# One layer of cross-attention and a mixture of experts: the first batch's head taken apart by blocks and batches, queries stacked by way of DRAM, and a later gate chain

## Chip, core and metric

One NeuronCore of a Trainium2 chip. The metric is the device time of one execution in microseconds, the median of three runs. TensorE (PE) multiplies, VectorE (DVE) and ScalarE (ACT) work on tiles in SBUF and PSUM, GpSimd (POOL) does slow elementwise work and issues DMAs, and SyncE (SP) issues most DMAs. The engines run side by side, each through its own list in order, and wait for one another by semaphores.

## The reference

Shapes: x is 4 x 256 x 128 (batches B, rows S, width D), the context 4 x 1601 x 128, 16 heads of 8 columns, 8 experts of 512 hidden columns. All is float32.

```python
def _L0_xattn_ref(q, k, v, mask, Wq, bq, Wk, bk, Wv, bv, Wo, bo):
    qh = _split_heads(q @ Wq + bq)
    kh = _split_heads(k @ Wk + bk)
    vh = _split_heads(v @ Wv + bv)
    scores = jnp.einsum('bhqd,bhkd->bhqk', qh, kh) / jnp.sqrt(jnp.float32(D))
    scores = scores + mask * -1000000000.0
    attn = jax.nn.softmax(scores, axis=-1)
    out = jnp.einsum('bhqk,bhkd->bhqd', attn, vh)
    out = out.transpose(0, 2, 1, 3).reshape(q.shape[0], -1, D)
    return out @ Wo + bo
...
x = x + _L0_xattn_ref(_layernorm(x, axis=-1), ctx_1024, ctx_1024, mask_Bx1xSxS2_ff0, ...)
x = x + _L0_ffn_ref(_layernorm(x, axis=-1), ...)   # top 2 of 8 experts by a normalised gate, gelu between W1 and W2
```

## The kernel before

**Slots.** A batch is worked through in 52 slots: 4 groups of 4 heads times 13 chunks of 128 keys. In a slot TensorE makes the scores of a chunk (`scores`, L665), VectorE adds the mask into a tile (`add_mask`, L1109), and ScalarE takes the exponential two slots later (`exps`, L831). In even slots TensorE also multiplies older tiles with the values (`values`, L716). VectorE and TensorE hand over through two score buffers, so TensorE is at most two slots ahead.

**Scores from bfloat16 parts.** Queries and keys are each cut into three bfloat16 parts (`qpart`, `kpart`), and the products that matter are summed in one matmul, for which the parts are stacked on partitions: `kstack` (51 rows for each of two heads) and `qstack`. The stacking is done by DMAs. For the keys SP issues 12 for each group of heads (`stack_keys`, L394). For the queries POOL issues 96 for all four batches together (L518). Three more rows hold a bound on the scores that is subtracted (`shift`, placed by `place_shift`, L403, six DMAs a batch); on the key side these rows hold ones (POOL's memsets, L461). The bound comes from the largest key (`key_extremes`, L927, and `bound`, L936).

**The head.** Ahead of slot 0 a list `before` is worked through on all engines: biases, context transposes (L580), keys (L584), normalised x and its transpose (L570), queries (L574), bound, values (L591), three mask pairs (L600). All four batches' queries are made there.

**Inside the slots.** A single PSUM bank (`misc`) serves all small steps. The lists `first_batch` and `during` give the slot of each: transposing the next batch's masks (L600, pair 3 at slot 48), the next batch's context, keys and values, and, for the batch before (offset -1), output projection (`wo`), normalisation (`xnT`, L634), gate (L638), the combination weights of the experts (`combT`, L643) and the expert biases. Expert products (`ffn_unit`: up L737, down L747) stand in slots that UP_SLOTS, MIXED_SLOTS and DOWN_SLOTS give, gelu in GELU_SLOTS. Numbers of 52 and more belong to the batch after.

**Two hand-written queues.** POOL, after its 96 query copies, adds a bias to x (L526), takes a power for the similarity norm (L529), and splits the next batch's keys (L480 cast, L485 to L492 pieces), for which it waits until VectorE's `bound` has read them. SP, in this order: next batch's masks 0 to 2, its first group of keys, the context of the batch after, the shift rows, masks 3 to 6, three more groups of keys. `stack_keys` waits for the split:

```python
def stack_keys(b, hg):
    if b > 0 or hg > 0:
        sp.wait_ge(ksplit_done, b + 1)
...
pool.wait_ge(sq_pool, 1)
nc.gpsimd.tensor_tensor(tiny[0:E, 3:4], tiny[0:E, 2:3], minus_half[0:E, 0:1], ALU.pow).then_inc(rsim_ready, 1)
...
if b + 1 < B:
    split_keys(b + 1)
    split_shift(b + 1)
```

A second form of the whole program (`exact`) stands behind a branch and does not run with this input.

Of the kernel before, what the change touches and what calls it, by code (L numbers as in the profile page):

```python
# [53 lines left out]
def layer(nc, x, ctx_kv, mask, Wq, bq, Wk, bk, Wv, bv, Wo, bo, Wp, sim, temp, W1, b1, W2, b2, out):  # L54
# [10 lines left out]
    QDMAS = 4 * len(TERMS)  # L65
# [5 lines left out]
    NT = B * TT  # L71
    FC = F // P
# [9 lines left out]
    before = [("bias", 0, 0)] + [("ctxT", 0, i) for i in range(NK4)] + [("kT", 0, i) for i in range(NK4)] + \  # L82
        [("xnT0", 0, i) for i in range(NT // 4)] + [("q", 0, i) for i in range(B * S // BANK)] + \
        [("shift", 0, 0)] + [("v", 0, i) for i in range(NK4)] + [("maskT", 0, i) for i in range(MB)]
# [4 lines left out]
                   (26, "simT", 0, 0), (28, "WpT", 0, 0), (30, "WpSim", 0, 0)]  # L89
    during = [(0, "maskT", 0, 5), (2, "maskT", 0, 6), (3, "v", 0, 1), (6, "v", 0, 2), (8, "v", 0, 3), (9, "oT", -1, 3),  # L90
              (10, "ctxT", 1, 0), (11, "onT", -1, 0), (12, "ctxT", 1, 1), (13, "wo", -1, 0), (14, "ctxT", 1, 2),
              (15, "ctxT", 1, 3), (16, "xnT", -1, 0), (17, "kT", 1, 0), (18, "gate", -1, 0), (19, "kT", 1, 1),
              (20, "oT", 0, 0), (21, "kT", 1, 2), (23, "kT", 1, 3), (26, "combT", -1, 0), (28, "b2", -1, 0),
              (32, "shift", 1, 0), (34, "oT", 0, 1), (42, "maskT", 1, 0), (44, "maskT", 1, 1), (46, "maskT", 1, 2),
# [5 lines left out]
    def by_act(step):  # L100
        return step[0] in SCALAR_KINDS
# [42 lines left out]
    values_in, given = {}, 0  # L144
    for g in range(0, B * SLOTS, 2):
        due = max(given, g - AHEAD + 1)
        ends = [n for n in range(given, due) if n % NCH == NCH - 1]
        due = ends[0] + 1 if ends else due
        values_in[g] = range(given, due)
        given = due  # L150
    values_left = range(given, B * SLOTS)


    taken_at = {g + 1: n // NCH for g, tiles in values_in.items() for n in tiles if n % NCH == NCH - 1}

    with ExitStack() as ctx:
# [99 lines left out]
        def attempt(ctx, exact):  # L256
# [6 lines left out]

            steps = list(before)
# [93 lines left out]
            def _(sp):  # L358
# [20 lines left out]
                def stack_keys(b, hg):  # L379
# [6 lines left out]
                    for kp in range(PARTS):  # L386
                        if b == 0 and hg == 0:

                            sp.wait_ge(*((kcopy_done, kp + 1) if kp < PARTS - 1 else (ksplit_done, 1)))
# [511 lines left out]
            def _(dve):  # L901
# [326 lines left out]
                for n, (kind, b, i) in enumerate(before):  # L1228
# [6 lines left out]
                    if n > 0:  # L1235
                        misc_step(n, kind, b, i)
# [81 lines left out]
```

## Time and profile before

| what | us |
|---|---|
| median of 3 runs | 475.88 (475.05 to 476.64) |
| the profiled execution | 476.47 |
| its span, first to last instruction | 474.9 |
| TensorE busy in it | 394.6 (83%) |
| VectorE busy | 368.3 (78%) |
| ScalarE busy | 309.5 (65%) |
| GpSimd busy | 122.6 (26%) |
| mean granted clock of TensorE | 0.926 |

Times in rows are microseconds from the start of the span. A row of the timeline has the start, the duration, the engine (SPq for SP's queue of issues), the line, the operation, the tile written and read, and the count; in brackets how long the engine idled ahead of it and what ended that. A row of the busy table by stretch has the stretch, its length, the busy time (and count) of PE, its weight loads, DVE, ACT and POOL, the granted clock (1.00 is 2.4 GHz, 0.50 is 1.2), the share of the DMA engines and GB/s.

### The profile page before, as it was taken

Reading aid. Unit: us, or ns where it says so; the run is one execution under the profiler, and the core shown is the slowest. Engines: PE = TensorE matmul, PEld = TensorE weight load, DVE = VectorE, ACT = ScalarE, POOL = GpSimd, SP = SyncE. Lnnn points to the kernel's source line nnn. Section 1 sums busy time; section 2 is a strip of 40 time slices with the busy share of each in tenths; the row PEclk is TensorE's granted clock in tenths of the full one; section 3 lists DMA queues with packets and bytes.
Section 4 is the critical chain, followed back from the end, with each engine's and each line's share of the span. In section 5 each row is a group of like instructions: output and inputs, shape, how many; then the busy total and the mean of one; then the engine's idle time right before and its main releaser. Section 6 shows DMA issues by size and latency. Waiting matters only on the chain.

```text
span 474.9 us, 9551 instructions
## 1 busy us (share of the span) xinstructions
PE 394.6 (83%) x3686; PEld 224.1 (47%) x3686; DVE 368.3 (78%) x590; ACT 309.5 (65%) x382; POOL 122.6 (26%) x221
## 2 busy tenths in 40 slices
PE   0816698678888979999998979999979799988793
PEld 0505233223443535654663536645635355366683
DVE  3395599889799798889875989899887898945432
ACT  1402497679677787678974796598947975963250
POOL 9269999480000018200000238000001000001000
PEclk9977589789899989999997989999989899989997
DMA  7023754934434000333340001133300000000000
GB/s 220 0 43 59 197 100 90 344 97 113 116 65 109 1 1 2 64 108 79 61 125 0 1 1 21 36 80 79 69 17 1 1 1 1 2 0 13 0 1 18
DMA packets 27698, 27.78 MB, mean 58 GB/s; under 512 B 6023, under 2 KB 21757, under 8 KB 27645
## 3 DMA queue, kind: packets, MB, share of 16 engines
q1 hardware_dynamic: 22492, 24.58, 21.2%
q0 software_dynamic: 3072, 1.59, 1.9%
q10 hardware_dynamic: 2080, 0.93, 0.8%
q8 instruction: 30, 0.49, 0.5%
q14 instruction: 24, 0.19, 0.1%
HBM read 15.04 MB, written 0.52 MB: 33 GB/s over the span
## 4 chain that ended last, share of the span: by engine, by line
PE 64%; DVE 19%; issue 7%; ACT 3%; POOL 2%; SPq 2%; DMA 1%; DVEq 0%; POOLq 0%; ACTq 0%
PE pv L716 17%; PE ffn L747 13%; PE ffn L737 10%; PE score L665 10%; DVE tiles L1109 9%; PE misc L600 3%; PE misc L584 2%; POOL kstack L461 2%; PE misc L591 2%; DVE kmax L927 1%; DVE hid L1178 1%; DMA mask_nat<-in_mask_Bx1xSxS_ff_dram 1%; SPq L394 1%; SPq L403 1%; PE score L584 1%
## 5 line engine op out<-in xcount | busy, mean ns | idle before, releaser
L1109 DVE TENSOR_TENSOR tiles<-score,maskT 128x1024 f32<-128x1024 f32 (+1 forms) x208 | 248.7, 1218 | 28.3 <-PE score L665 16.4
L831 ACT ACTIVATE tiles<-tiles 128x1024 f32<-128x1024 f32 (+1 forms) x208 | 210.2, 1052 | 26.4 <-DVE tiles L1109 24.6
L716 PE MATMUL pv<-tiles,vals 128*9 128x256 f32 (+1 forms) x1664 | 117.0, 402 | 0.1
L665 PE MATMUL score<-qstack,kstack 51*128 51x256 bf16 (+1 forms) x832 | 85.1, 289 | 10.0 <-DVE tiles L1109 9.7
L747 PE MATMUL ffn<-w,hid 128*128 128x128 f32 x512 | 67.9, 285 | 2.1 <-DVE xs L1195 1.3
L737 PE MATMUL ffn<-xn2T,w 128*128 128x256 f32 x256 | 67.8, 401 | 1.6 <-DVE hid L1178 1.5
L747 PEld LDWEIGHTS ffn<-w,hid 128*128 128x128 f32 x512 | 62.4, 196 | 8.7 <-issue 5.5
L665 PEld LDWEIGHTS score<-qstack,kstack 51*128 51x128 bf16 (+1 forms) x832 | 25.6, 97 | 76.3 <-issue 38.7
L716 PEld LDWEIGHTS pv<-tiles,vals 128*9 128x9 f32 (+1 forms) x1664 | 36.3, 92 | 49.1 <-issue 24.9
L535 POOL TENSOR_TENSOR rstd<-var_eps,minus_half 128x2 f32<-128x2 f32 x4 | 2.8, 706 | 211.9 <-DVE var_eps L1029 211.9
L518 POOL DMA_DIRECT2D qstack<-hid x96 | 52.3, 554 | 12.3 <-DVE hid L962 12.3
L737 PEld LDWEIGHTS ffn<-xn2T,w 128*128 128x128 f32 x256 | 45.9, 194 | 15.2 <-issue 6.5
L840 ACT ACTIVATE hid<-ffn,bias_cols 128x256 f32<-128x256 f32 x48 | 20.1, 470 | 37.6 <-PE ffn L737 36.4
L1195 DVE SCALAR_TENSOR_TENSOR xs<-ffn,comb,xs 128x128 f32<-128x128 f32 x64 | 22.3, 348 | 23.8 <-PE ffn L747 22.8
L851 ACT ACTIVATE hid<-hid 128x1024 f32<-128x1024 f32 x32 | 31.8, 1048 | 3.4 <-DVE hid L1178 2.8
L1178 DVE TENSOR_TENSOR hid<-ffn,bias_cols 128x512 f32<-128x512 f32 x40 | 26.9, 687 | 8.6 <-PE ffn L737 8.0
L600 PE MATMUL misc<-ident,mask_nat 128*128 128x128 f32 (+1 forms) x92 | 17.2, 312 | 11.1 <-DMA mask_nat<-in_mask_Bx1xSxS_ff_dram 8.6
L817 ACT ACTIVATE maskT<-misc 128x512 f32<-128x512 f32 (+1 forms) x25 | 14.0, 558 | 17.8 <-PE misc L600 17.8
L485 POOL TENSOR_TENSOR kT<-kT,kpart 128x128 f32<-128x128 f32 (+1 forms) x39 | 14.8, 417 | 22.6 <-DVE ub L936 22.6
L600 PEld LDWEIGHTS misc<-ident,mask_nat 128*128 128x128 f32 (+1 forms) x92 | 11.4, 155 | 17.0 <-issue 11.2
L809 ACT ACTIVATE kT<-misc,bias_cols 128x512 f32<-128x512 f32 (+1 forms) x13 | 7.8, 601 | 16.2 <-PE misc L584 16.2
L492 POOL TENSOR_TENSOR kpart<-kT,kpart 128x128 bf16<-128x128 f32 (+1 forms) x39 | 14.8, 415 | 0.2
(162 smaller groups left out, 280.1 us busy)
## 6 DMA issues: line engine op xcount, KB each, us to landing
mask_nat<-in_mask_Bx1xSxS_ff_dram SPq DMA_DIRECT2D x24, 256.0 KB, 3.4
kstack<-kpart SPq DMA_DIRECT2D x64, 75.0 KB
kstack<-kpart SPq DMA_DIRECT2D x64, 50.0 KB
ctx_nat<-in_ctx_dram SPq DMA_DIRECT2D x4, 768.0 KB
w<-in_L_ffn_W_dram SPq DMA_DIRECT2D x1, 2048.0 KB, 8.3
kstack<-kpart SPq DMA_DIRECT2D x64, 25.0 KB
qstack<-hid POOLq DMA_DIRECT2D x96, 16.0 KB, 2.3
xs<-in_x_dram ACTq DMA_DIRECT2D x1, 512.0 KB, 7.2
```

The lines of the kernel that those rows point to most:

```text
L518: pool.dma_start(qstack[row:row + times * (HD - 1) + 1:times, :, pair], qpart[qp][head * HD:(head + 1) * HD, :].rearrange("d (b s) -> d b ...
L600: last = nc.tensor.transpose(misc[0:k, at:at + P], mask_nat[:, n4 % MB, t, j * P:j * P + k], ident[:, :])
L665: last = nc.tensor.matmul(to[0:k, a * BANK + j * S:a * BANK + (j + 1) * S], kstack[rt, pair, ch * P:ch * P + k], qstack[rt, b, pair], star ...
L716: last = nc.tensor.matmul(pv[32 * j:32 * j + HD + 1, 0:S], vals[0:k, ch, 4 * hg + j, :], tiles[0:k, g % NB, at:at + S], start=(ch == 0), s ...
L737: last = nc.tensor.matmul(bank[:, j * S:(j + 1) * S], w1[:, h * HALF + e, c * P:(c + 1) * P], xn2T[:, :], start=True, stop=True)
L747: last = nc.tensor.matmul(bank[:, 0:D], hid[:, e * FC + c, part * P:(part + 1) * P], w2[:, (h * HALF + e) * FC + c, :], start=(c == 0), st ...
L831: nc.scalar.activation(tiles[0:k, g % NB, :], tiles[0:k, g % NB, :], ACT.Exp).then_inc(exp_done, 1)
L840: last = nc.scalar.activation(hid[:, c, :], ffn[(b * UNITS + place[unit]) % 2][:, j * S:(j + 1) * S], ACT.Identity, bias=bias_cols[:, k:k ...
L851: nc.scalar.activation(layer_e, layer_e, ACT.Gelu).then_inc(gelu_done, 1)
L1109: return nc.vector.tensor_tensor(tiles[0:k, buffer, :].rearrange("p (h s) -> p h s", h=4), scores[0:k, :].rearrange("p (h s) -> p h s", h= ...
L1178: nc.vector.tensor_tensor(hid[:, e * FC + 2 * part:e * FC + 2 * part + 2, :], ffn[(b * UNITS + place[unit]) % 2][:, :].rearrange("p (c s) ...
L1195: nc.vector.scalar_tensor_tensor(out=xs[:, n2, :], in0=ffn[n % 2][:, 0:D], scalar=comb[:, t, g_e:g_e + 1], in1=xs[:, n2, :], op0=ALU.mult, ...
```

## The change

In the head: the context comes in four loads with a semaphore each; x in two (first batch, then the rest); key blocks are multiplied, and cut into parts, one by one as they come; only the first batch's queries are made there. The rows of ones are made by a short memset and two DMAs. Three of the four value tiles of the first batch and the other batches' queries move into its slots (queries: transposes at slots 5 and 9, products at 11 and 13, splits on VectorE in slots 15 to 18). Query parts are written to DRAM and read back into `qstack` in another order, with all eight pairs of a head side in one DMA; those of batches 1 to 3 stand on POOL behind the similarity norm, which moves from slot 12 to 24. `place_shift` issues three DMAs in place of six. Steps of odd slots stand behind the scores and the mask addition. The normalisation, gate, key bound and expert slots move by one to six slots, and all second halves of up products in the first half of the experts go to ScalarE (DVE_FROM).

```diff
-UP_SLOTS = [17, 17, 19, 19, 21, 21, 23, 23]
-GELU_SLOTS = [24, 54]
+UP_SLOTS = [19, 19, 21, 21, 23, 23, 25, 25]
+GELU_SLOTS = [26, 54]
-DVE_FROM = 2
-CHOOSE_SLOTS = [20, 21]
-KEY_SLOTS = [19, 22, 23, 25]
-BOUND_SLOT = 26
-NORM_SLOT = 14
-COMBINE_SLOT = 24
-MIXED_SLOTS = [27, 27, 29, 29, 31, 33, 33, 35, 35, 37, 37, 39, 39, 41, 43, 45]
+DVE_FROM = 4
+CHOOSE_SLOTS = [21, 22]
+KEY_SLOTS = [27, 29, 30, 31]
+BOUND_SLOT = 32
+NORM_SLOT = 15
+COMBINE_SLOT = 25
+MIXED_SLOTS = [27, 27, 29, 31, 31, 33, 33, 35, 35, 37, 39, 39, 41, 43, 45, 47]
...
                     for i in range(PARTS):
-                        for a in range(2):
-                            row = RT * a + i
-                            sp.dma_start(qstack[row:row + 1, b], shift_part[i][a:H:2, :]).then_inc(shift_in, 16)
+                        sp.dma_start(qstack[i:i + RT + 1:RT, b], shift_part[i][:, :]).then_inc(shift_in, 16)
...
+                link(nc.gpsimd.memset(ones, 1.0))
+                for a in range(2):
+                    pool.dma_start(kstack[RT * a:RT * a + PARTS, :, :], each_row(ones, PAIRS)).then_inc(ones_in, 16)
-                for a in range(2):
-                    nc.gpsimd.memset(kstack_flat[RT * a:RT * a + PARTS, :].bitcast(U32),
-                                     0x3F803F80).then_inc(consts, 1)
...
+                def send_queries(b0, b1, first):
+                    for qp in range(PARTS):
+                        pool.wait_ge(qsplit_done, first + qp + 1)
+                        pool.dma_start(q_dram[qp, :, b0 * S:b1 * S],
+                                       qpart[qp][:, b0 * S:b1 * S]).then_inc(q_out[first + qp], 16)
+                    for b in range(b0, b1):
+                        for qp, kp in sorted((qp, kp) for kp, qp in TERMS):
+                            pool.wait_ge(q_out[first + qp], 16)
+                            times = PARTS - kp
+                            for a in range(2):
+                                row = RT * a + ROW0[kp] + qp
+                                heads = q_dram[qp, a * HD:(a + 1) * HD, b * S:(b + 1) * S]
+                                heads = bass.AP(heads.tensor, heads.offset,
+                                                [list(heads.ap[0]), [2 * HD * B * S, PAIRS], list(heads.ap[1])])
+                                pool.dma_start(qstack[row:row + times * (HD - 1) + 1:times, b], heads
+                                               ).then_inc(qs_in[b], 16)
...
+                send_queries(0, 1, 0)
+                pool.wait_ge(ve_ready, 2)
+                nc.gpsimd.tensor_tensor(rstd[:, TT:NT], var_eps[:, TT:NT], minus_half[:, TT:NT],
+                                        ALU.pow).then_inc(rstd_ready, 1)
...
                 pool.wait_ge(sq_pool, 1)
                 nc.gpsimd.tensor_tensor(tiny[0:E, 3:4], tiny[0:E, 2:3], minus_half[0:E, 0:1],
                                         ALU.pow).then_inc(rsim_ready, 1)
+                send_queries(1, B, PARTS)
...
                         scores(b, slot // NCH, slot % NCH)
+                        if slot % 2 == 1:
+                            for step in at_slot[b, slot]:
+                                misc_step(*step)
...
-                        if b == 0 and slot == 12:
+                        if b == 0 and slot == 24:
                             norm_sim()
+                        if b == 0 and REST_SLOT <= slot <= REST_SLOT + PARTS:
+                            if slot == REST_SLOT:
+                                dve.wait_ge(act_took, by_scalar[number["q", 0, len(QTILES) - 1]])
+                            split_queries(1, B, PARTS, slot - REST_SLOT)
-                        if b == 0 and slot == 25:
+                        if b == 0 and slot == 27:
                             scale_sim()
```

On POOL, between the first power (`rstd`) and the split of the second batch's keys, this stood (`hid` holds the query parts, three numbers behind a name are partitions and runs):

```order
L473 TENSOR_TENSOR rstd<-var_eps,minus_half 128x8
L518 DMA qstack<-hid 8x4x256 x96
L526 TENSOR_TENSOR xs<-xs,bo_all 128x1024
L529 TENSOR_TENSOR tiny<-tiny,minus_half 8x1
L480 CAST kpart<-kT 128x1601
L485 TENSOR_TENSOR kT<-kT,kpart 128x128 x12
```

and now stands:

```order
L483 TENSOR_TENSOR rstd<-var_eps,minus_half 128x2
L490 DMA q_scratch<-hid 128x256 x3
L501 DMA qstack<-q_scratch 8x8x256 x12
L541 TENSOR_TENSOR rstd<-var_eps,minus_half 128x6
L547 TENSOR_TENSOR xs<-xs,bo_all 128x1024
L550 TENSOR_TENSOR tiny<-tiny,minus_half 8x1
L490 DMA q_scratch<-hid 128x768 x3
L501 DMA qstack<-q_scratch 8x8x256 x36
L509 CAST kpart<-kT 128x1601
L514 TENSOR_TENSOR kT<-kT,kpart 128x128 x12
```

The copies of the later batches moved from ahead of the bias addition to between the power (`tiny`) and the key cast.

On SP, from the second batch's first masks to its fourth mask pair, this stood (`shift_part` holds the shift rows):

```order
L375 DMA mask_nat<-in_mask_Bx1xSxS_ff_dram 128x2x256 x3
L394 DMA kstack<-kpart 24x1x1601 x4
L394 DMA kstack<-kpart 16x1x1601 x4
L394 DMA kstack<-kpart 8x1601 x4
L364 DMA ctx_nat<-in_ctx_dram 128x12x128
L366 DMA ctx_nat<-in_ctx_dram 65x128
L403 DMA qstack<-shift_part 1x8x256 x6
```

and now stands:

```order
L390 DMA mask_nat<-in_mask_Bx1xSxS_ff_dram 128x2x256 x3
L409 DMA kstack<-kpart 24x1x1601 x4
L409 DMA kstack<-kpart 16x1x1601 x4
L409 DMA kstack<-kpart 8x1601 x4
L378 DMA ctx_nat<-in_ctx_dram 128x4x128 x3
L381 DMA ctx_nat<-in_ctx_dram 65x128
L416 DMA qstack<-shift_part 2x8x256 x3
```

The context load became two issues longer, the shift three shorter, and the order stayed.

On TensorE, in slots 15 to 18 of a later batch, this stood (`onat` holds the normalised rows, `wg` the gate's weights):

```order
L580 MATMUL misc<-ident,ctx_nat 128x65
L665 MATMUL score<-qstack,kstack 128x256 x4
L634 MATMUL misc<-ident,onat 128x128 x2
L665 MATMUL score<-qstack,kstack 128x256 x4
L716 MATMUL pv<-tiles,vals 9x256 x8
L584 MATMUL misc<-ctxT,wk 128x512
L665 MATMUL score<-qstack,kstack 128x256 x4
L737 MATMUL ffn<-xn2T,w 128x256 x4
L638 MATMUL misc<-wg,xn2T 128x136 x2
```

and now, in slots 15 to 19, stands:

```order
L694 MATMUL score<-qstack,kstack 128x256 x4
L607 MATMUL misc<-ident,ctx_nat 128x65
L613 MATMUL misc<-ctxT,wk 128x512
L694 MATMUL score<-qstack,kstack 128x256 x4
L745 MATMUL pv<-tiles,vals 9x256 x8
L694 MATMUL score<-qstack,kstack 128x256 x4
L613 MATMUL misc<-ctxT,wk 128x512
L663 MATMUL misc<-ident,onat 128x128 x2
L694 MATMUL score<-qstack,kstack 128x256 x4
L745 MATMUL pv<-tiles,vals 9x256 x8
L694 MATMUL score<-qstack,kstack 128x256 x4
L667 MATMUL misc<-wg,xn2T 128x136 x2
```

The transposes of the normalised rows moved from slot 16 to 18, behind two key products, and the gate from 18 to 19, ahead of the up products.

## Rows read from the trace of the kernel before

**Rows 1.** Busy time by stretch: the head, then the first three batches' slots.
```profile
0.00:51.50 51.50, 20.40 (x80) 14.20 (x82) 25.72 (x55) 10.12 (x14) 38.03 (x59) 0.85 0.37 92
51.50:128.50 77.00, 63.59 (x652) 24.50 (x655) 67.57 (x80) 58.23 (x68) 46.12 (x87) 0.84 0.57 150
128.50:222.10 93.60, 85.30 (x858) 45.71 (x861) 83.32 (x126) 71.21 (x91) 17.16 (x35) 0.98 0.24 53
222.10:324.00 101.90, 95.45 (x921) 54.02 (x923) 86.26 (x134) 77.32 (x97) 17.12 (x35) 0.95 0.20 43
```

**Rows 2.** Timeline of the head, all engines.
```profile
1.80 10.90 POOL L461 MEMSET kstack<- 3x6404 uint32 x2
...
8.03 1.65 DVE L1213 BATCH_NORM_STATS2 stats<-xs 128x6 f32<-128x128 f32 x8 [6.07 <-DMA xs<-in_x_dram]
...
16.79 3.75 PE L584 MATMUL score<-ctxT,wk 128*128 128x512 f32 x4 [0.79 <-ACT ctxT L800]
...
24.67 18.39 SPq L394 DMA_DIRECT2D kstack<-kpart  x12
...
50.46 1.09 PE L600 MATMUL misc<-ident,mask_nat 128*128 128x128 f32 x4 [6.30 <-DMA mask_nat<-in_mask_Bx1xSxS_ff_dram]
```

**Rows 3.** Timeline of VectorE: query splits in the head, and slots 24 and 25.
```profile
26.40 0.69 DVE L962 CAST hid<-w 128x1024 bf16<-128x1024 f32 x1
...
30.26 1.22 DVE L968 SCALAR_TENSOR_TENSOR qabs<-w 128x1024 bf16<-128x1024 f32 x1
...
85.97 2.35 DVE L1109 TENSOR_TENSOR tiles<-score,maskT 128x1024 f32<-128x1024 f32 x2
```

**Rows 4.** Timeline of POOL in the first batch.
```profile
27.40 52.30 POOL L518 DMA_DIRECT2D qstack<-hid x96 [12.27 <-DVE hid L962]
...
84.08 1.52 POOL L480 CAST kpart<-kT 128x1601 bf16<-128x1601 f32 x1 [1.46 <-DMA kstack<-kpart]
91.17 4.94 POOL L485 TENSOR_TENSOR kT<-kT,kpart 128x128 f32<-128x128 f32 x13 [5.57 <-DVE ub L936]
```

**Rows 5.** Line L518 alone: duration ns min/median/max, first and last start.
```profile
L518 POOL DMA_DIRECT2D qstack<-hid x96: 544/544/1046, 27.4 to 79.2; - x96
...
DMA to landing us min/median/max: 1.8/2.3/6.2
```

**Rows 6.** Timeline of SP's issues behind the split of the second batch's keys.
```profile
102.78 8.86 SPq L394 DMA_DIRECT2D kstack<-kpart  x12
111.69 0.44 SPq L364 DMA_DIRECT2D ctx_nat<-in_ctx_dram  x1
...
112.92 4.07 SPq L403 DMA_DIRECT2D qstack<-shift_part  x6
117.03 3.97 SPq L375 DMA_DIRECT2D mask_nat<-in_mask_Bx1xSxS_ff_dram  x4
```

**Rows 7.** Timeline of TensorE at slot 48 of the first batch.
```profile
119.98 0.63 PE L600 MATMUL misc<-ident,mask_nat 128*128 128x128 f32 x4 [2.33 <-DMA mask_nat<-in_mask_Bx1xSxS_ff_dram]
```

**Rows 8.** TensorE's waits in the whole span: us in total, times, longest.
```profile
PE misc L643 <- DVEq L1089: 9.1, 3, 3.2
...
PE misc L634 <- DVE onat L1055: 5.6, 4, 1.5
```

**Rows 9.** Busy time by stretch, behind the third batch's waits for normalised rows and combine.
```profile
250.60:257.40 6.80, 6.64 (x31) 2.45 (x32) 3.65 (x5) 2.03 (x3) 0.00 (x0) 0.50 0.00 0
277.90:281.30 3.40, 3.40 (x27) 1.19 (x27) 3.30 (x7) 3.37 (x5) 0.29 (x1) 0.50 0.02 5
```

**Rows 10.** Timeline of the second batch from slot 26 to slot 48.
```profile
178.78 0.33 DVE L936 TENSOR_SCALAR ub<-qabs,kmax 128x256 f32<-128x256 bf16 x1
...
189.17 1.20 DVE L1109 TENSOR_TENSOR tiles<-score,maskT 128x1024 f32<-128x1024 f32 x1
...
200.98 4.07 SPq L403 DMA_DIRECT2D qstack<-shift_part  x6
...
215.04 0.66 PE L600 MATMUL misc<-ident,mask_nat 128*128 128x128 f32 x4 [0.43 <-DVE onat L1015]
```

More of the change, by code:

```diff
@@ L71, in layer @@
     NT = B * TT
+    QTILES = [(0, TT), (TT, 3 * TT), (3 * TT, NT)]
+    REST_SLOT = 15
     FC = F // P
@@ L100, in by_act @@
     def by_act(step):
+        if step[1] == 0 and step[0] in ("kT", "xnT0", "q"):
+            return step[0] != "kT" and step[2] > 0
         return step[0] in SCALAR_KINDS
@@ L141, in layer @@
     UNITS, DOWNS = len(order), per_batch["down"]
[L144 to L154, printed above, removed]
+    q_dram = nc.dram_tensor("q_scratch", [PARTS, P, B * S], BF16, kind="Internal").ap()
     with ExitStack() as ctx:
@@ L262, in attempt @@
             turn = BUFFERS - 2
+            ahead = AHEAD - 2 if exact else AHEAD
+            values_in, given = {}, 0
+            for g in range(0, B * SLOTS, 2):
+                due = max(given, g - ahead + 1)
+                ends = [n for n in range(given, due) if n % NCH == NCH - 1]
+                due = ends[0] + 1 if ends else due
+                values_in[g] = range(given, due)
+                given = due
+            values_left = range(given, B * SLOTS)
+            taken_at = {g + 1: n // NCH for g, tiles in values_in.items() for n in tiles if n % NCH == NCH - 1}
             steps = list(before)
@@ L765, in _ @@
                         scores(b, slot // NCH, slot % NCH)
+                        if slot % 2 == 1:
+                            for step in at_slot[b, slot]:
+                                misc_step(*step)
                         for tile in values_in.get(g, ()):
@@ L970, in misc_step @@
+                        dve.wait_ge(dve_took, by_vector[number["bias", 0, 0]])
+                        nc.vector.tensor_scalar(qs[:, 0:S], misc[:, 0:S], INV_SQRT_D, bias_cols[:, EF:EF + 1],
+                                                ALU.mult, ALU.add).then_inc(dve_took, 1)
+                        dve.wait_ge(dve_took, by_vector[n])
+                        for part in range(PARTS + 1):
+                            split_queries(0, 1, 0, part)
                     elif kind == "v":
@@ L1228, in _ @@
                 for n, (kind, b, i) in enumerate(before):
-                    if kind == "shift":
-                        for part in range(NK4):
-                            key_extremes(0, part)
-                        split_keys_first()
+                    if kind == "kT" and i == 0:
+                        scale_first(0, TT, 1)
                     if kind == "v" and i == 0:
+                        dve.wait_ge(x_in, 16)
+                        norm_first(TT, NT, 2)
+                        scale_first(TT, NT, 2)
```

255 lines of the change are left out of this document (148 added, 107 removed).

## Prediction

> **What bounds the kernel now.** I first read the busy time by stage [rows 1]. In the 51.5 us ahead of the first score TensorE is busy for 20.4 us; in the later batches it is busy for 91 and 94% of the time (second and third; the fourth is like them), so there the time is TensorE's, plus what it idles. The first batch's 52 slots lie between: 77.0 us, TensorE busy for 63.6 and VectorE for 67.6.
>
> The head's timeline [rows 2] shows a chain. TensorE begins at 12.8 us behind two memsets of 10.90 us on POOL; the key blocks follow; SP starts the first four row copies of keys at 24.67, and its twelve copies take until 43.1 because the second and third key parts come late; six shift copies and the mask load follow, and at 50.46 TensorE transposes the fourth mask pair, for which it idled 6.30 us on the DMA.
>
> Then POOL's and SP's own rows in the first batch, since SP works through an order written by hand. POOL issues 96 query copies from 27.40 to 79.70, casts the next batch's keys at 84.08 and splits them from 91.17 on [rows 4]. SP cannot pass "stack the next batch's keys" until that split is done. From 102.78 it issues 12 key copies, two loads of ctx, six shift copies, and at 117.03 the mask pair for slot 48 [rows 6]. TensorE waits for that pair: 2.33 us idle at 119.98 [rows 7]. So the end of the first batch already hangs on the POOL queue, by a little. This is the view on which I build.
>
> Last, TensorE's waits [rows 8]: 9.1 us in three places for the gate's combine (L643), and 5.6 us in four for the normalised rows (L634). After one of the latter the granted clock is 0.50 for 6.8 us in which TensorE is busy for 6.64 [rows 9].
>
> **The head.** The 10.90 us of memsets leave the front (a shorter memset and two DMAs make the rows of ones). Loads now limit the start: x, issued at 0.80, is waited for until 8.03 [rows 2]; bias rows stand behind 0.8 MB of ctx and the key weight, and I take 9.2 for them (estimate). Three key blocks at 1.88 us (3.75 for two, rows 2), the bias, the short block, seven transposes at 0.25 and a query product of one batch (0.98) make 8.9, and ACT's step 0.7 with hand-overs: the first key part is complete at about 19.4 instead of 24.7. The blocks' second and third parts follow at 22.4 and 23.7, so SP's twelve copies at 0.70 run without the hole: to 27.8. Three shift copies at 0.68 instead of six: 29.8. The mask takes 2.95 from issue to use (117.03 to 119.98) [rows 6, 7], its transposes 1.1: first score at 34 instead of 51.5, a gain of 17.5 us there. VectorE's side is ready earlier (shift at about 25.7), so it costs nothing while SP is that long.
>
> **The query rows, by POOL.** A batch's queries now take 3 writes to DRAM and 12 reads back; all four batches 12 and 48 instead of 96 copies (with the writes of three batches put together, 6 and 48). One copy costs 544 ns, all 96 alike but the first ones (maximum 1046) [rows 5]; it has 32 runs of 512 B on its written side. A read back has 64 runs of 512 B on its read side, a write 128. No row prices that. From below: 0.54 for each, as now. From above: all of the price grows with the runs: 1.09 and 2.18. I take a third of the price as growing: 0.72 for a read, 1.05 for a write. SP's copies speak for a fixed part: 12 key copies, of 24, 16 and 8 rows, take 0.74 each, six of a single row 0.68 [rows 6].
>
> In the first batch the splits are of a quarter of the width (five instructions from 26.40 to 31.48 now [rows 3], so about 1.3 us), done at about 19.4; a write lands some 2.3 after its issue [rows 5], and POOL is through at 28, 31 or 38 us for the three prices. Behind it stand on POOL the second rstd, on VectorE six row scalings and the first value tile, for which TensorE waits ahead of the first score: 3.6 us. So the first score is at 34, 35 or 41.6.
>
> **What that meets at slot 48.** The other batches' 3 writes and 36 reads stand on POOL behind the power of the similarity norm, which waits for VectorE after slot 24, and ahead of the next batch's key cast. Slot 24's mask addition starts at 85.97 now [rows 3], 34.5 after the first score. Within those slots VectorE gains three value tiles (1.7) and three quarters of the query splits (3.8), loses the similarity norm (0.9) and three key extremes (2.0), and TensorE gains about 5 us of products: I take 4 more. With the addition and the norm behind it that is 40.6 after the first score: 75.6 at the middle price. Power 0.6; 3 writes and 36 reads 29.4 (22 to 46); cast 1.6; then from the split to the mask at slot 48 what it is now, 91.17 to 119.98, less 2.0 for three shift copies and plus 1.0 for two more ctx issues: 27.8. Sum 135.0 against 119.98, **15 us later**. At the low price 126.6 (6.6 later), at the high 157.9 (38 later). Without that wait slot 48 would be reached at about 109: of the 17.5 us gained in front nothing is left, and TensorE idles some 25 us there. It will come out of it at 0.50 granted clock; I add 1.5.
>
> **Later batches.** The bound moves from slot 26 to 32, so the split starts 11.6 us later (in the second batch from 178.8 to 190.4, behind slot 32's addition [rows 10]). SP's shift copies end there at 205.05 [rows 10]; with 11.6 more, 2.0 less and 1.0 more, 215.6, and the mask at 218.6, where TensorE gets to it at 215.04 [rows 10]: 3.6 us of new wait, and 1.3 in the third batch (no ctx load). Clock after these: 3.4 (estimate, as after the waits above). Against that, normalising in slot 15 and transposing in slot 18 leaves the rows a whole slot more: I give back three waits of 1.5 and half of the slow clock behind them (3.3 for the third batch's 6.8 us [rows 9], 1.7 for one of 3.4 in the fourth): 9.4. The combine's three waits of about 3.1 do not all go: the last up products move to slot 25 and gelu to 26, with the first down product still at 27. There ACT must change its table and run a gelu behind an exp before TensorE may go on; I take three quarters of each wait as staying, 0.8 given back each: 2.4. DVE_FROM moves two bias additions a batch from VectorE to ACT, neither the limit: nothing. Odd slots' steps behind the scores: the score no longer waits for the step's bank, which matters only where TensorE waits; I count nothing. Sum: 9.4 + 2.4 - 4.9 - 3.4 = 3.5 gained.
>
> **Sum.** The profiled execution took 476.47 around a span of 474.9; the median of the three runs is 475.88, and 0.3% (1.4 us) of it is what I take as not to be told from no change. 15 + 1.5 - 3.5 = 13: the profiled execution would come to 489.5, the median, 0.6 lower, to 488.9, so **489 us**, slower by 2.7%. Its own range, with reads between 0.62 and 0.85: 481 to 498.
>
> **Rivals.**
> - *A copy costs the same however many runs it has* (0.54 for all 54). Then slot 48 is 6.6 late: 475.9 + 6.6 + 1 - 3.5 = 480. For it: 96 equal copies, and SP's weak dependence on rows. Against: POOL's copies of one form tell nothing of another. The Trainium skill, "DMA: Bandwidth & Descriptors", section "Anatomy of one DMA", puts descriptor generation as small, with many to be had before it shows; by that 0.54 would be the price and 480 the time. No row here can show it.
> - *The price is all in the runs* (1.09, 2.18): 475.9 + 38 + 1.5 - 3.5 = 512. For it: nothing but that the split between fixed and growing is unknown.
> - *The gate chain gives back all its waits* (faster). Place: slots 16 to 28 of the three later batches. Price: waits 4.4 and 9.2, slow clock 5.0, and 5.1 for a stretch of 3.4 us behind each combine [rows 9], together 23.7, if gelu is no new wait. At the low price of POOL 475.9 + 6.6 + 4.9 - 23.7 = 464; at the middle price 472. It decides once it gives more than POOL's lateness and the two new waits of 4.9 together, 11.5 to 20 us. For it: the waits are there [rows 8]; against: gelu's place.
> - *No net effect*: gains and losses of these sizes can meet within 1.4 us: 476.
>
> **Chances.** Forecast 0.45; flat price 0.20; gate chain 0.20; all in the runs 0.10; no net effect 0.05. The range 466 to 500 leaves out the dear case and the lower part of the gate case, under 0.2 together. Slower: 0.45 + 0.20 + 0.10, less 0.05 for a flat price with more given back: 0.70. Faster: 0.20 and 0.02 of that: 0.22. Same: 0.08.
>
> **What would show it.** The first score near 35 us; POOL's read backs from 22 on at 0.6 to 0.85 us each; the 36 reads between about 79 and 106; the next batch's key split starting after 100; TensorE idle for 15 us or more ahead of the mask transposes of slot 48, released by the mask's DMA; the second batch's first mask addition near 144 instead of 128.5. I am wrong if POOL's 39 DMAs are through before 90, if slot 48 does not wait, or if the three later batches together lose or gain over 10 us.

## The result, and the profile after

The changed kernel takes 492.5 us (median; 489.5 to 496.9), the kernel before 475.9 beside it: 1.034 times as long, 95% interval 1.030 to 1.039. So it is slower, near the 489 that was forecast and inside both ranges. The profiled execution took 491.7 us around a span of 490.1.

Busy time by stretch in the changed kernel, as in [rows 1] (length, then busy us of TensorE, its weight loads, VectorE, ACT and POOL, then TensorE's granted clock, DMA share, GB/s): head, four batches of slots, tail.

```profile
0.00:38.30 38.30, 15.80 (x56) 10.14 (x58) 18.59 (x58) 9.15 (x17) 16.85 (x33) 0.88 0.51 125
38.30:146.30 108.00, 71.28 (x675) 29.99 (x671) 73.31 (x88) 60.41 (x72) 37.48 (x73) 0.79 0.42 115
146.50:245.80 99.30, 86.48 (x857) 46.46 (x853) 82.19 (x124) 72.51 (x95) 17.11 (x35) 0.97 0.23 51
245.80:345.10 99.30, 91.67 (x921) 53.72 (x917) 84.60 (x132) 78.60 (x101) 17.11 (x35) 0.98 0.20 44
345.10:432.90 87.80, 81.94 (x870) 46.75 (x867) 79.28 (x122) 71.32 (x87) 2.10 (x3) 0.98 0.10 19
432.90:490.10 57.20, 44.78 (x329) 36.54 (x321) 23.32 (x72) 23.68 (x37) 2.09 (x3) 0.97 0.02 6
```

The head is 13.2 us shorter than in [rows 1]. The first batch is 31 us longer, though TensorE does only 7.7 us more work in it: that stretch has lost all that the head gained, and 18 us on top. The second batch is 5.7 longer, the third 2.6 shorter.

All but about 1 of the 31 us lies in two places. From the first score to its arrival at slot 48 TensorE now takes 79.7 us (38.00 to 117.72), where it took 66.2 (51.5 to 117.65, which is 119.98 less the wait of 2.33 in [rows 7]): 13.5 us more, so that it is at slot 48 no earlier than before, although the slots begin 13 us earlier. The other 16.8 are its wait there. Where the wait comes from, POOL's timeline in the changed kernel tells (start, us, engine, line, operation, what it waited for):

```profile
26.35 6.73 POOL L501 DMA_DIRECT2D qstack<-q_scratch  x12 [1.90 <-DMA q_scratch<-hid]
...
84.77 0.55 POOL L550 TENSOR_TENSOR tiny<-tiny,minus_half 8x1 f32<-8x1 f32 x1 [46.22 <-DVE tiny L1166]
85.28 1.73 POOL L490 DMA_DIRECT2D q_scratch<-hid  x3
87.81 19.96 POOL L501 DMA_DIRECT2D qstack<-q_scratch  x36 [0.80 <-DMA q_scratch<-hid]
107.77 1.54 POOL L509 CAST kpart<-kT 128x1601 bf16<-128x1601 f32 x1
109.39 4.96 POOL L514 TENSOR_TENSOR kT<-kT,kpart 128x128 f32<-128x128 f32 x13
```

SP's issues behind that split, in the same kernel:

```profile
121.02 8.87 SPq L409 DMA_DIRECT2D kstack<-kpart  x12
129.93 1.54 SPq L378 DMA_DIRECT2D ctx_nat<-in_ctx_dram  x3
...
132.04 1.68 SPq L416 DMA_DIRECT2D qstack<-shift_part  x3
133.76 4.57 SPq L390 DMA_DIRECT2D mask_nat<-in_mask_Bx1xSxS_ff_dram  x4
```

And TensorE in the head and where it arrives at slot 48:

```profile
11.29 0.29 PE L587 MATMUL ffn<-ident,bias_rows 34*128 34x34 f32 x1 [4.68 <-issue]
13.25 2.04 PE L613 MATMUL score<-ctxT,wk 128*128 128x512 f32 x2 [1.68 <-ACT ctxT L839]
...
38.00 1.03 PE L694 MATMUL score<-qstack,kstack 51*128 51x256 bf16 x8
...
117.28 0.44 PE L645 MATMUL misc<-ident,osum 128*128 128x128 f32 x2
136.85 1.09 PE L629 MATMUL misc<-ident,mask_nat 128*128 128x128 f32 x4 [19.12 <-DMA mask_nat<-in_mask_Bx1xSxS_ff_dram]
```

POOL waits 46.22 us for the norm of slot 24, issues its 39 DMAs, and only then casts and splits the keys; SP has nothing it may issue until that is done, and the mask of slot 48 is the last thing in its row. TensorE is through with slot 47 at 117.72 and stands for 19.12 us. It is the chain of [rows 4, 6, 7], with 39 DMAs more in its middle: the split starts at 109.39 instead of 91.17.

TensorE's waits over the whole changed span (us, times, longest):

```profile
PE misc L629 <- DMA mask_nat<-in_mask_Bx1xSxS_ff_dram: 29.9, 4, 19.1
...
PE ffn L776 <- ACT hid L906: 6.2, 3, 2.7
...
PE ffn L776 <- issue: 2.7, 1, 2.7
...
PE misc L663 <- DVE onat L1125: 1.3, 2, 1.2
```

The combine's waits of [rows 8] (9.1) are gone, and those for normalised rows are 1.3 instead of 5.6. New are three waits of 2.7 us at the first down product (L776) of the later batches: two are in the 6.2, whose third, of 0.8 in the tail, the kernel before has too, and the one of the second batch is listed without a releaser ("issue"). All three end when ACT is through with the first piece of gelu. New are also the mask's in slot 48 of later batches, which are in the 29.9 with 4.9 in the head and 19.1.

### The profile page after: what moved, and what is told of

Read it like the earlier page. It is cut to its first block, busy times and chain, and to the rows that moved or that the text cites. A ratio compares the mean times of both kernels' runs of the same rounds, so it can differ in the third digit from the quotient of the medians.

```text
span 490.1 us, 9548 instructions
## 1 busy us (share of the span) xinstructions
PE 392.1 (80%) x3688; PEld 223.7 (46%) x3688; DVE 361.3 (74%) x593; ACT 315.9 (64%) x404; POOL 92.7 (19%) x181
## 4 chain that ended last, share of the span: by engine, by line
PE 65%; DVE 9%; POOL 7%; SPq 5%; ACT 4%; issue 4%; DMA 3%; ACTq 2%; DVEq 0%; POOLq 0%
PE pv L745 16%; PE ffn L776 13%; PE ffn L766 12%; PE score L694 11%; DVE tiles L1179 4%; POOL qstack L501 4%; PE misc L629 3%; SPq L409 3%; DMA mask_nat<-in_mask_Bx1xSxS_ff_dram 2%; PE misc L620 2%; PE misc L613 2%; ACTq L915 2%; PE misc L607 1%; POOL kT L514 1%; POOL kpart L521 1%
## 5 line engine op out<-in xcount | busy, mean ns | idle before, releaser
L745 PE MATMUL pv<-tiles,vals 128*9 128x256 f32 (+1 forms) x1664 | 114.1, 394 | 0.9 <-DVE osum L1239 0.8
L694 PE MATMUL score<-qstack,kstack 51*128 51x256 bf16 (+1 forms) x832 | 85.1, 287 | 10.6 <-DVE tiles L1179 10.4
L776 PE MATMUL ffn<-w,hid 128*128 128x128 f32 x512 | 68.9, 288 | 10.1 <-ACT hid L906 6.2
L776 PEld LDWEIGHTS ffn<-w,hid 128*128 128x128 f32 x512 | 63.2, 199 | 15.8 <-issue 12.5
L766 PE MATMUL ffn<-xn2T,w 128*128 128x256 f32 x256 | 65.3, 391 | 0.1
L766 PEld LDWEIGHTS ffn<-xn2T,w 128*128 128x128 f32 x256 | 44.8, 190 | 10.9 <-issue 3.9
L895 ACT ACTIVATE hid<-ffn,bias_cols 128x256 f32<-128x256 f32 x64 | 26.8, 470 | 33.6 <-PE ffn L766 32.3
L629 PE MATMUL misc<-ident,mask_nat 128*128 128x128 f32 (+1 forms) x92 | 17.8, 321 | 33.9 <-DMA mask_nat<-in_mask_Bx1xSxS_ff_dram 29.9
L501 POOL DMA_DIRECT2D qstack<-q_scratch x48 | 26.7, 565 | 2.7 <-DMA q_scratch<-hid 2.7
L1248 DVE TENSOR_TENSOR hid<-ffn,bias_cols 128x512 f32<-128x512 f32 x32 | 22.0, 687 | 5.1 <-PE ffn L766 3.9
L620 PE MATMUL misc<-wv,ctxT 128*128 128x128 f32 (+1 forms) x104 | 17.9, 319 | 0.7 <-ACT hid L860 0.7
L607 PE MATMUL misc<-ident,ctx_nat 128*128 128x128 f32 (+1 forms) x44 | 8.1, 298 | 10.9 <-DMA ctx_nat<-in_ctx_dram 4.6
```

The source lines that it names most:

```text
L501: pool.dma_start(qstack[row:row + times * (HD - 1) + 1:times, b], heads).then_inc(qs_in[b], 16)
L620: last = nc.tensor.matmul(misc[0:k, j * P:(j + 1) * P], ctxT[:, c * P:c * P + k], wv[:, :], start=True, stop=True)
L629: last = nc.tensor.transpose(misc[0:k, at:at + P], mask_nat[:, n4 % MB, t, j * P:j * P + k], ident[:, :])
L694: last = nc.tensor.matmul(to[0:k, a * BANK + j * S:a * BANK + (j + 1) * S], kstack[rt, pair, ch * P:ch * P + k], qstack[rt, b, pair], star ...
L745: last = nc.tensor.matmul(pv[32 * j:32 * j + HD + 1, 0:S], vals[0:k, ch, 4 * hg + j, :], tiles[0:k, g % NB, at:at + S], start=(ch == 0), s ...
L766: last = nc.tensor.matmul(bank[:, j * S:(j + 1) * S], w1[:, h * HALF + e, c * P:(c + 1) * P], xn2T[:, :], start=True, stop=True)
```

## Experiments

All ratios are to the kernel before, measured beside each on the same chip, with 95% intervals.

**1. The norm at slot 12 again.**

```diff
-                        if b == 0 and slot == 24:
+                        if b == 0 and slot == 12:
                             norm_sim()
```

> One line: the similarity norm on VectorE goes back from slot 24 to slot 12 of the first batch. Theory (POOL's queue sets the end of the first batch): the 39 query DMAs then hang only on the query splits of slots 15 to 17, so the 36 reads start near 73 instead of 87.8 and are through near 93; the next key split starts right behind the bound of slot 32 (its row is at 96.7 in the changed kernel), at about 97 instead of 109.4; TensorE's wait at slot 48 falls from 19.1 to about 7; time 492.5 - 12 = 480 or so. Rival (the first batch is long because of its own slots, half clock and odd-slot order, and the wait only takes up slack): the wait shrinks, but the time stays above 489.

Measured: 482.0 us, ratio 1.010 (1.006 to 1.014). POOL's timeline of this kernel:

```profile
72.76 3.40 POOL L501 DMA_DIRECT2D qstack<-q_scratch  x6
76.79 16.60 POOL L501 DMA_DIRECT2D qstack<-q_scratch  x30 [0.63 <-DMA q_scratch<-hid]
93.38 1.54 POOL L509 CAST kpart<-kT 128x1601 bf16<-128x1601 f32 x1
96.02 4.92 POOL L514 TENSOR_TENSOR kT<-kT,kpart 128x128 f32<-128x128 f32 x13 [1.11 <-DVE ub L1013]
```

The split now waits for VectorE's bound (ub) and starts 13.4 us earlier. TensorE's row at slot 48:

```profile
123.41 1.08 PE L629 MATMUL misc<-ident,mask_nat 128*128 128x128 f32 x4 [6.86 <-DMA mask_nat<-in_mask_Bx1xSxS_ff_dram]
```

6.86 instead of 19.12, and the gain, 2.4% of the time before, is about as large as the wait was shortened. The theory holds; by the rival the time would have stayed.

**2. The later batches' reads behind the key split.** The writes of all three batches and the second batch's 12 reads stay in front. (`send_queries` now takes the batches to read, and behind PARTS those to write.)

```diff
-                send_queries(1, B, PARTS)
+                send_queries(1, 2, PARTS, 1, B)
...
                         split_shift(b + 1)
+                    if b == 0:
+                        send_queries(2, B, PARTS, 0, 0)
```

> The 24 reads of the third and fourth batches' query rows go on POOL behind the second batch's key split; the writes and the second batch's 12 reads stay in front of it, and the norm stays in slot 24. Theory: 24 x 0.554 = 13.3 us leave the front of the key cast, which comes at about 94.5 instead of 107.8; the split is then held by slot 32's bound at 96.7: starts near 97, as with the norm at slot 12, and the time is the same 480. Rival (the price of the DMAs isn't what delays the mask; it is SP's chain behind the split or the late slots): the split comes earlier, but the mask transposes of slot 48 do not, and the time stays above 489.

Measured: 483.3 us, ratio 1.015 (1.008 to 1.022). POOL's timeline:

```profile
83.71 1.73 POOL L490 DMA_DIRECT2D q_scratch<-hid  x3
86.23 6.71 POOL L501 DMA_DIRECT2D qstack<-q_scratch  x12 [0.80 <-DMA q_scratch<-hid]
92.94 1.54 POOL L509 CAST kpart<-kT 128x1601 bf16<-128x1601 f32 x1
95.62 4.92 POOL L514 TENSOR_TENSOR kT<-kT,kpart 128x128 f32<-128x128 f32 x13 [1.15 <-DVE ub L1015]
...
109.66 13.28 POOL L501 DMA_DIRECT2D qstack<-q_scratch  x24
```

Another edit, the same effect: the split again starts at the bound (95.62), and TensorE's wait at slot 48 is 8.24. What counts is when POOL is through with what stands ahead of the key split, by an earlier start or a shorter list alike.

**3. Keys' extremes and bound in the slots of before.**

```diff
-KEY_SLOTS = [27, 29, 30, 31]
-BOUND_SLOT = 32
+KEY_SLOTS = [19, 22, 23, 25]
+BOUND_SLOT = 26
```

> KEY_SLOTS and BOUND_SLOT go back to those of the kernel before (19, 22, 23, 25 and 26). Theory: the first batch does not change (there POOL's queue ends at 107.8, long behind either bound; second batch's first mask addition stays at 146.5 within 1), but the waits on the mask at slot 48 of the second and third batches (4.0 and 1.9) and the slow clock of 3.4 us at 237.4 go: 6 to 8 us, time near 485.5. Rival (the late bound, and not the DMAs, sets the first batch's end): the second batch starts near 135, time below 480. Rival (key extremes in slots 19 to 25 lengthen those slots as much): no change.

Measured: 488.9 us, ratio 1.024 (1.018 to 1.030). The first batch did not get shorter, against the first rival; its slots took 2.7 us longer (second batch's first mask addition at 149.6), since key extremes now stand ahead of the norm, in slots 19, 22 and 23. POOL's power behind that norm:

```profile
87.50 0.55 POOL L550 TENSOR_TENSOR tiny<-tiny,minus_half 8x1 f32<-8x1 f32 x1 [48.50 <-DVE tiny L1166]
```

It comes 2.7 us later than at 84.77. TensorE's waits for masks in this kernel:

```profile
PE misc L629 <- DMA mask_nat<-in_mask_Bx1xSxS_ff_dram: 21.9, 1, 21.9
```

One wait is left: those in the later batches are gone, and the second batch's slots take 95.3 us instead of 99.3. So the late bound is a second, smaller cost of the change; in the time it only just shows (1.024 against 1.034, their intervals meet at 1.030). That the first batch would not change by more than 1 us was a miss.

**4. The first down products two slots later.**

```diff
-MIXED_SLOTS = [27, 27, 29, 31, 31, ...
+MIXED_SLOTS = [29, 29, 30, 31, 31, ...
```

> The first three down products of a batch go from slots 27, 27, 29 to 29, 29, 30; all other slots as in the changed kernel. Theory: the three waits of 2.7 us for gelu at slot 27 (slots of 5.7, 5.9 and 5.2 us, against 3.0 to 3.2 before the change) go, since gelu has two more slots; slots 29 and 30 get longer by the work that moves there, and the first batch stays as it is: 5 to 8 us, time near 486. Rival (TensorE is the bound in these batches and the wait comes back at the next down product, or ACT is late by the gelu's length in any case): the wait moves to slot 29 and the time stays within 2 us of 492.5.

Measured: 486.0 us, ratio 1.018 (1.011 to 1.025). Of the waits at the first down products this is left:

```profile
PE ffn L776 <- ACT hid L906: 0.8, 1, 0.8
```

It is the one in the tail that the kernel before has too; the three of 2.7 us are gone. So the gelu waits, 8.1 us in all, were a real price of the later up products, and with them went 6.5 us of the median. They hardly came back: slot 29 of the second batch takes 3.1 us instead of 2.7.

**5. The four edits together.**

> The four edits together: norm in slot 12, the 24 later reads behind the key split, keys' extremes and bound in the slots of before, down products at 29, 29, 30. Theory: POOL's 3 writes and 12 reads are through near 82, the key split starts behind the bound of slot 26 at about 89 and the mask of slot 48 lands near 117, about when TensorE gets there, so the wait of 19.1 is 0 to 2; the two waits at slot 48 of later batches and the three for gelu go as well. 492.5 - 18 - 2 for the clock - 5 - 7 = 460, faster than before by 3%. Rival (the pieces overlap: other waits in the first batch take over once the mask comes in time): the edits alone gave 10.5, 9.2, 3.6 and 6.5; if no more than one of the first two counts and the rest is lost to the slower clock, 470 to 473.

Measured: 464.2 us, ratio 0.979 (0.971 to 0.987): faster than before. The wait at slot 48 is 2.7 us. The time is 4 more than the theory's 460 and well under the rival's 470; experiment 8 finds more than these 4 in the order of odd slots. Even without the wait the second batch begins no earlier than in the kernel before (first mask addition at 129.2, there 128.5): the slots of the first batch still take what the head gives, and the gain lies in the later batches.

**6. The gate chain's slot lists alone, on the kernel before.** UP_SLOTS, GELU_SLOTS, DVE_FROM, CHOOSE_SLOTS, NORM_SLOT, COMBINE_SLOT and MIXED_SLOTS of the change, and in the list of steps (the entries that moved, lines broken anew):

```diff
-(16, "xnT", -1, 0), (17, "kT", 1, 0), (18, "gate", -1, 0), (19, "kT", 1, 1), (20, "oT", 0, 0), (21, "kT", 1, 2),
-(23, "kT", 1, 3), (26, "combT", -1, 0), (28, "b2", -1, 0)
+(16, "kT", 1, 0), (17, "kT", 1, 1), (18, "xnT", -1, 0), (19, "gate", -1, 0), (20, "kT", 1, 2), (21, "oT", 0, 0),
+(22, "kT", 1, 3), (28, "combT", -1, 0), (30, "b2", -1, 0)
```

> The kernel before with the slot lists of the gate chain alone (norm in 15, xnT in 18, gate in 19, choosing in 21 and 22, combine in 25, its transposes in 28 and 30, up products and gelu two slots later, down products as in the change, DVE_FROM 4, key blocks in 16, 17, 20, 22); head, queries, bound and the order in odd slots as before. Theory: the head and the first batch stay (second batch's first mask addition at 128.5), the waits for xnT (5.6) and combine (9.1) go, three waits of 2.7 for gelu come: 6 to 8 us, time near 469. Rival (the later batches were shortened by the odd slots' order and not by this list): no gain, 475 to 477.

Measured: 467.3 us, ratio 0.983 (0.976 to 0.990). Its busy time by stretch, the second to fourth batches:

```profile
128.10:218.80 90.70, 83.79 (x857) 45.52 (x860) 82.15 (x124) 72.27 (x95) 17.15 (x35) 1.00 0.25 56
218.80:314.60 95.80, 90.73 (x921) 52.75 (x919) 84.81 (x132) 78.34 (x101) 17.12 (x35) 1.00 0.21 46
314.60:404.50 89.90, 84.36 (x871) 47.62 (x874) 79.69 (x124) 71.43 (x87) 2.10 (x3) 0.96 0.10 19
```

Against 93.6 and 101.9 us in [rows 1] the second and third batches are 2.9 and 6.1 shorter. So one half of the change is a gain of 1.7% by itself, without the order in odd slots. The waits for gelu are there too (6.2 and 2.7, as in the changed kernel).

**7. The other half alone: the changed kernel with the slot lists of before** (gate chain, key extremes and bound).

> The changed kernel with the slot lists of before (gate chain, keys' extremes and bound); the head, the queries by DRAM, the norm in slot 24 and the order in odd slots stay. Theory: first score near 38, the first batch as long as with the bound at 26 (about 110, wait on the mask of 20 to 23), the later batches as before or a little shorter by the odd slots' order: 476 - 13 + 32 = 495, at most 3 under it. Rival (the gate chain's list is what costs, and the front gains): under 485.

Measured: 492.4 us, ratio 1.038 (1.030 to 1.046). TensorE's wait for the mask of slot 48 is 20.9 us in the first batch. The new front alone loses what the whole change loses; put on it with the bound at 26 the gate chain gives 1.4% (1.038 to 1.024, experiment 3; the intervals just meet), and with the late bound it gives nothing that can be told (1.034).

**8. Odd slots' steps in front of the scores, in the combined kernel,** on TensorE, and likewise on VectorE ahead of the mask addition.

```diff
-                        if slot % 2 == 0:
-                            for step in at_slot[b, slot]:
-                                misc_step(*step)
+                        for step in at_slot[b, slot]:
+                            misc_step(*step)
...
-                        if slot % 2 == 1:
-                            for step in at_slot[b, slot]:
-                                misc_step(*step)
```

> The combined kernel with the steps of odd slots in front of the scores again, on TensorE and VectorE, as before the change. Theory (the order was counted at nothing, since it matters only where TensorE waits): within 3 us of the combined kernel. Rival (behind the scores, steps no longer hold up the scores, worth up to 0.5 us in each of some 45 odd slots with a step): slower by 8 us or more. Rival (the steps of slots 1, 3 and 5 of the first batch, 2.6 to 3.7 us long in the changed kernel, are long because of the order): faster by 3 us or more.

Measured: 458.0 us (453.8 to 460.1), ratio 0.964 (0.958 to 0.971), where the combined kernel had 464.2 (463.1 to 469.3) on the same chip. The last rival was right on the time, and the order costs some 6 us there, where I had counted nothing. By the traces it is 5.3 in the first batch's slots and 4.4 in the second's, more than the medians differ, as the profiled execution of this kernel is the fastest of its four. The rival's place was only part of it: by the starts of the mask additions slots 0 to 5 give 1.6 of the 5.3, slots 32 to 35 another 2.6. TensorE's waits in the first batch of the combined kernel, for VectorE's copies out of the step's bank and others:

```profile
PE misc L615 <- DVE onat L1087: 2.8, 1, 2.8
PE misc L631 <- DMA mask_nat<-in_mask_Bx1xSxS_ff_dram: 2.7, 1, 2.7
PE misc L635 <- DVE wg L1074: 2.1, 1, 2.1
PE misc L631 <- DVE vals L1048: 1.6, 2, 0.8
```

And of the kernel with odd steps in front, same stretch:

```profile
PE misc L631 <- DMA mask_nat<-in_mask_Bx1xSxS_ff_dram: 4.5, 1, 4.5
PE misc L635 <- DVE wg L1070: 1.1, 1, 1.1
PE misc L631 <- DVE vals L1044: 0.9, 2, 0.5
...
PE misc L615 <- DVE onat L1083: 0.5, 1, 0.5
```

The waits for copies fall from 6.5 to 2.5 us. That fits the code: with the order of the change VectorE copies a step's bank out behind the mask addition of some 1.2 us, and the next step, which writes the same bank, waits for that copy. The waits show it for the first batch, for 4 of its 5.3 us. In the second batch TensorE's waits for VectorE's copies (`onat`, `xs`, `vals`) fall from 4.6 to 1.7 us, 2.9 of the 4.4.

**9. The same edit on the changed kernel itself.**

> The changed kernel with the steps of odd slots in front of the scores again, and nothing else. Theory (the order behind the scores makes the first batch's early slots longer: in the combined kernel slots 0 to 23 took 46.0 us with it and 42.5 without): the norm of slot 24, POOL's DMAs and the mask of slot 48 come 3 to 4 us earlier, the second batch is 4 us shorter, the third and fourth the same within 1.5: 492.5 - 8 = 484. Rival (the first batch hangs on POOL alone, so only the second batch gains): 488. Rival (the order counts only where no DMA is waited for, and the two merely trade): 491 to 494.

Measured: 491.7 us, ratio 1.031 (1.020 to 1.043). A miss: nothing that can be told from the 1.034 of the change. POOL's power of the norm starts at 82.96 instead of 84.77, 1.8 us earlier and not 3.5; TensorE's longest wait for a mask is 21.0 instead of 19.1. What TensorE saves in the slots it waits longer at slot 48, as long as POOL's queue decides there. The second batch is 0.9 us shorter and not 4, the third 2.3 shorter and the fourth 1.8 longer; so in the changed kernel counting nothing was right, and in one without the wait it was not.

**10 to 12. Towards a better kernel,** each on the kernel of experiment 8. First the mask of slot 48 ahead of ctx and shift on SP:

```diff
                         stack_keys(b + 1, 0)
+                        load_mask(b + 1, MB, MB + 1)
                         if b + 2 < B:
                             load_ctx(b + 2)
                         place_shift(b + 1)
-                        load_mask(b + 1, MB, NM2)
+                        load_mask(b + 1, MB + 1, NM2)
```

> The combined kernel with odd steps in front, and on SP the first mask load of the next batch's second part (the pair of slot 48) moved ahead of the next load of ctx and of the shift copies. In the trace without it these stand from 105.14 to 108.97 in front of that mask, and TensorE waits 4.5 us for it at slot 48. Theory: the wait falls to about 1, as 3.8 us go from in front of the mask; 3 to 4 us less than the 458.0 of that kernel: 454. Rival (the landing of the mask, not its issue, is late): no change.

Measured: 456.1 us, ratio 0.960 (0.951 to 0.969). The wait at slot 48 fell from 4.5 to 0.8 and the first batch from 85.0 to 82.4 us, but the time can't be told from the 458.0 (0.964); its profiled span is 452.3 against 451.9, with 1.5 us more in the second batch. Inconclusive.

Then ACT's eight late loads by POOL, behind the first rstd:

```diff
-                for dst, src in ((wv[:, :], Wv), (bv_all[:, :], rows(bv, P)), ...
-                    act.dma_start(dst, src).then_inc(w_in, 16)
...
+                for dst, src in ((wv[:, :], Wv), (bv_all[:, :], rows(bv, P)), ...
+                    pool.dma_start(dst, src).then_inc(w_in, 16)
```

> The combined kernel with odd steps in front, and ACT's eight later loads (value weight to temperature) issued by POOL behind the first rstd. In the trace without it ACT's queue issues them until 11.3 (one of them takes 3.85 us, the next 1.92), so ACT copies the first ctx block at 12.6, though TensorE had it at 6. Theory: ACT copies it near 6.5; the key product then waits for the bias rows alone (11.4) and the key blocks follow without ACT's copies between; SP's key copies start near 19.5 instead of 21.5, the first score comes 2 us earlier, and so does the rest: 456. Rival (the loads are late for the first value tile, or the bias rows come still later): first score at 37.9 or behind.

Measured: 453.7 us, ratio 0.950 (0.939 to 0.960). TensorE's head in this kernel:

```profile
11.61 0.29 PE L593 MATMUL ffn<-ident,bias_rows 34*128 34x34 f32 x1 [4.96 <-issue]
11.82 2.07 PE L619 MATMUL score<-ctxT,wk 128*128 128x512 f32 x2
...
36.35 0.60 PE L700 MATMUL score<-qstack,kstack 51*128 51x256 bf16 x4
```

ACT copies the first ctx block at 5.80 instead of 12.59, the key product starts at 11.82 instead of 13.33 right behind the bias rows, and SP's key copies at 20.00 instead of 21.48; the first score is 0.9 us earlier and not 2, since those copies take 10.6 instead of 10.0. The intervals of this kernel and of experiment 8 touch, and the spans are 452.7 and 451.9, so a gain in the total isn't shown.

> Both of the last edits on the combined kernel with odd steps in front. Theory: they add up, 3.5 and 2: about 452.5, 5% under the kernel before. Rival (the mask's wait already hides what the head gives): 454.

Measured: 454.5 us, ratio 0.951 (0.941 to 0.961). Not told apart from either alone. These last three are 4 to 5% faster than the kernel before and 7 to 8% faster than the change.

## Why the prediction was right, step by step

*The mechanism* was right, and experiments 1, 2 and 7 show it: the queries' DMAs on POOL, between the norm of slot 24 and the key split, move the mask of slot 48. Worked out were 15.0 us later; it was 16.9 (136.85 against 119.98). The rest of its sum came out near as well: in the profiled executions the first batch loses another 1.1 behind slot 48 (forecast 1.5), the rest gains 2.8 (forecast 3.5), together 15.2 against 13. But the terms of the 15 were off on both sides and met by luck:

- *First score:* 38.0, not 34 to 35. Key copies start at 21.67 and not at 19.4: the bias rows came at 11.29 and not at 9.2, and ACT's first copy was held up by its own queue. And SP took 0.88 us a copy, not 0.70.
- *Slots to the norm:* 46.8 us from the first score to POOL's power, not 40.6. I took 4 us more than before for slots 0 to 23; they took 10.2 more (44.6 against 34.4), in which TensorE is busy for 6.9 more and idles 3.3 more. The order in odd slots is 1.8 of the 6.2 that the term was short (experiment 9, the same kernel; 3.5 in the combined kernel, experiment 8). The rest I have not taken apart; the granted clock was 0.50 for 17.1 us from 36.0 on, and before for 13.7 from 49.2 on.
- *Price of the DMAs:* 19.96 us for 36 reads, 0.554 each, and 0.577 for a write. I had 0.72 and 1.05, so the 29.4 of this term were 22.5. This is the term that was mis-sized most, and the flat-price rival had it right. Its time, 480, was still wrong: against its first score of 34 the two terms above came 10 us later.
- *From split to mask:* 27.46 us, forecast 27.8.

TensorE idled 19.1 us and not 25, since it got to slot 48 at 117.7 and not at 109. I had 9 us of the head's gain left at that point, to be lost in the wait; nothing was left, since the first batch's longer slots had taken it up. The sum does not show this error, because the wait ended last. The second batch began at 146.5, forecast near 144.

*Later batches:* the new waits of the late bound were 3.6 and 1.3 in the forecast; 4.0 and 1.9 were measured, and experiment 3 takes them away. The combine's waits went wholly, where I had three quarters of each staying; but what I had put down as their rest, ACT's gelu ahead of the down product, came as three waits of 2.7 us, forecast 2.3 (three quarters of 3.1). That giving gelu two more slots takes them away (experiment 4) shows them to be gelu's. From the second batch's first mask addition to the end it is 343.6 us against 346.4 in the profiled executions, a gain of 2.8; forecast 3.5.

*Gate chain gives back all its waits:* half right. The combine's waits went and those for normalised rows nearly so, but gelu's three waits of 2.7 us came in their place, and the rival's price of 23.7 supposed that there were none. Alone the list gives 1.7%, about 8 us, with these waits in it (experiment 6); in the changed kernel, under the late bound, it gives nothing that can be told (experiment 7).

*Odd slots at nothing:* right for the changed kernel (experiment 9) and wrong where no DMA covers it (experiment 8). DVE_FROM was not tried alone.

## What to carry to other kernels

Before moving work onto a queue, read what stands behind it in that queue and who waits for that: here the DMAs became 54 instead of 96, and yet 17 us were lost at slot 48 because 39 of them, 24 not needed for over 100 us, came to stand ahead of a key split on which SP's whole order hangs. And read what the stage behind a shorter head takes on: the slots began 13 us earlier, but with work moved into them and their odd steps reordered they were 13.5 us longer up to slot 48, so that the head's gain was used up without the wait. Which of the moved pieces cost how much was not tried apart. Two changes that share a bound are to be tried apart: half of this one was a gain of 1.7%, and with five pieces of it put elsewhere or undone the whole was 4% faster than before instead of 3% slower. An edit counted at nothing because "something else is waited for" comes due when that wait is removed.

## What the runs showed of the hardware that was not expected

The price of a DMA issued by POOL hardly depends on how finely it is cut: 0.544 us with 32 runs of 512 B [rows 5], 0.554 with 64 of 512 B, 0.577 with 128 of 1536 B. The Trainium skill, "DMA: Bandwidth & Descriptors", section "Anatomy of one DMA — SWDGE (gpsimd) path", says that generating descriptors is a small part and that many can be had before it shows; the trace agrees.

One and the same load can hold up its issuing engine over ten times as long, on the same queue. ACT's timeline in the head of the changed kernel:

```profile
4.96 4.75 ACTq L915 DMA_DIRECT2D wp<-in_L_ffn_Wp_dram  x1
```

ACT's timeline of the kernel before, same load:

```profile
5.06 0.36 ACTq L859 DMA_DIRECT2D wp<-in_L_ffn_Wp_dram  x1
```

POOL's timeline of the kernel with the loads on POOL, same load:

```profile
9.11 0.56 POOL L488 DMA_DIRECT2D wp<-in_L_ffn_Wp_dram  x1
```

ACT could do no arithmetic for these 4.75 us; its first copy of ctx starts at 12.51 in the changed kernel and at 5.80 with the loads on POOL. SP's three mask loads, which took 1.41 us in the kernel before, took 6.03 at the same time, and 6.78 when ACT issued nothing beside them, so it is not the two engines' issuing against each other alone. Both came with the new head; which part of it holds them was not told apart.
